# A post-norm transformer layer on one core: weight differences read over four batches instead of three, and the last two normalisations rearranged

### What is the reference?

```python
def _binary_diff_weight(w, base):
    d = w - base
    return base + jnp.mean(jnp.abs(d)) * jnp.sign(d)

# attention, per batch: x is (4, 512, 512), 32 query heads and 8 key heads of 16
q, k, v = rope(x @ Wq.T), rope(x @ Wk.T), x @ Wv.T
logits  = where(causal, q @ k.T * 0.25, finfo.min)
x = layernorm(x + (softmax(logits) @ v) @ Wo.T)
# feed-forward, F = 1792: W1, W2, W3 = _binary_diff_weight(w, mean_w) of each pair
x = layernorm(x + (silu(x @ W1.T) * (x @ W3.T)) @ W2.T)
```

### Which lines change?

The 42 weight pairs go over steps of all four batches: five steps in batches 0 and 1 (steps 1, 2, 5, 6, 7), six in batch 2 (1, 2, 4 to 7) and five in batch 3 (1 to 5), two pairs a step as before. The coefficients are formed at step 6 of batch 3, and the load of batch 3's rows moves from step 1 to step 6. In the last iteration of the feed-forward part the accumulation of batches 2 and 3 gives row sums too; ScalarE squares the rows less their mean and sums them, in place of the batch statistics on VectorE. Means, variances and scales get a second set of buffers. ScalarE normalises batch 0, tiles 2 and 3 of batch 1 and tile 3 of batch 3; VectorE normalises tiles 0 and 1 of batch 1, all of batch 2 and tiles 0 to 2 of batch 3. The stores wait accordingly, and the last four go out in the order 0, 1, 3, 2.

```diff
...
 CO_LOAD = (0, 9)
+CO_STEPS = ((1, 2, 5, 6, 7), (1, 2, 5, 6, 7), (1, 2, 4, 5, 6, 7), (1, 2, 3, 4, 5))
+COEF_STEP, COEF_AT, MEANS_AT = 6, 6, 2
 X_LOAD = (0, 6)
...
+def coefficient_steps():
+    work, later = {}, {}
+    steps = [(b, st) for b in range(B) for st in CO_STEPS[b]]
+    for i, (b, st) in enumerate(steps):
+        work[b, st] = 2 * i
+        if i + 1 < len(steps):
+            at = steps[i + 1]
+            if at[0] * NKV + at[1] > b * NKV + st + 1:
+                at = divmod(at[0] * NKV + at[1] - 1, NKV)
+            later[at] = 2 * i + 3
+    return work, later
+CO_WORK, CO_LATER = coefficient_steps()
 def uses(prev, cur, nxt):
...
             order.append(("turn", st))
-        if st == 3 and cur and not nxt:
-            order.append(("coef", st))
         if OUT_STEP <= st < NKV - 1 and prev:
             order.append(("out", st))
+        if st == COEF_STEP and cur and not nxt:
+            order.append(("coef", st))
     return {what: n for n, what in enumerate(order)}
...
         asum = top.enter_context(nc.sbuf_tensor("asum", [P, 3, NCO], F32))
-        few = top.enter_context(nc.sbuf_tensor("few", [P, 7, QT], F32))
+        few = top.enter_context(nc.sbuf_tensor("few", [P, 11, QT], F32))
         csum, coef, sd, mean, shift, rs, expo = (few[:, n] for n in range(7))
+        of_batch = [(mean, sd, rs, shift), tuple(few[:, n] for n in range(7, 11))]
         onesf = top.enter_context(nc.sbuf_tensor("onesf", [P, P], F32))
...
                                 stacks(tile, b + (who == "nxt"), r + b * N_ROPE, 2)
-                            if sec.cur and not sec.nxt and st == 1:
+                            if sec.cur and not sec.nxt and st == COEF_STEP:
                                 sp.wait_ge(co_abs, 3 * NCO + 2)
...
                     for b in range(B - 1):
-                        sp.wait_ge(normed, (b + 1) * QT)
+                        if b < 2:
+                            sp.wait_ge(normed, QT + 2 * b)
+                        if b:
+                            sp.wait_ge(normed_late, 4 * b - 2)
                         sp.dma_start(out[b], y[:, b * QT:(b + 1) * QT, :]).then_inc(stored, 16)
-                    for n in range(2):
-                        for done, count, t in ((normed, (B - 1) * QT, n), (normed_late, 0, n + 2)):
-                            sp.wait_ge(done, count + n + 1)
-                            sp.dma_start(out[B - 1, :, t, :], y[:, (B - 1) * QT + t, :]).then_inc(stored, 16)
+                    for t, done, count in ((0, normed_late, 7), (1, normed_late, 8), (3, normed, 7), (2, normed_late, 9)):
+                        sp.wait_ge(done, count)
+                        sp.dma_start(out[B - 1, :, t, :], y[:, (B - 1) * QT + t, :]).then_inc(stored, 16)
                     sp.wait_ge(stored, (B - 1 + QT) * 16)
...
                                 remainder(r)
-                            if sec.nxt and st:
-                                diff(b, 2 * st - 2)
+                            if (b, st) in CO_WORK:
+                                diff(CO_WORK[b, st])
                             t = sec.tile(st, 5)
...
                                 low(r)
-                            if sec.nxt and st:
-                                diff(b, 2 * st - 1)
+                            if (b, st) in CO_WORK:
+                                diff(CO_WORK[b, st] + 1)
                             if t and st != OUT_STEP:
...
                     for b in range(B):
+                        mean_b, sd_b, rs_b, shift_b = of_batch[b % 2]
                         pool.wait_ge(var2_out, b + 1)
-                        pool.tensor_tensor(rs[:], sd[:], expo[:], ALU.pow).then_inc(std2_out, 1)
+                        pool.tensor_tensor(rs_b[:], sd_b[:], expo[:], ALU.pow).then_inc(std2_out, 1)
                         pool.wait_ge(std2_out, b + 1)
-                        pool.tensor_tensor(shift[:], mean[:], rs[:], ALU.mult).then_inc(shift2_out, 1)
-                        if b == 0:
+                        pool.tensor_tensor(shift_b[:], mean_b[:], rs_b[:], ALU.mult).then_inc(shift2_out, 1)
+                        if b == 1:
                             low_h(2)
...
-                    def std(b):
+                    def squares(b):
+                        col = b % 2 * 2 + 1
+                        for t in range(QT):
+                            if b == 3:
+                                act.wait_ge(squared, t + 1)
+                            act.wait_ge(mean2_out, (b - 2) * QT + t + 1)
+                            act.activation(Wr[0][:, t % 3, t // 3], y[:, b * QT + t, :], ACT.Square, bias=of_batch[b % 2][0][:, t:t + 1],
+                                           accum_out=bnst[:, t, col:col + 1]).then_inc(squared, 1)
+                    def std(b, tiles):
                         act.wait_ge(shift2_out, b + 1)
-                        for t in range(QT if b < B - 1 else 2):
+                        rs_b, shift_b = of_batch[b % 2][2:4]
+                        for t in tiles:
                             yt = y[:, b * QT + t, :]
-                            act.activation(yt, yt, ACT.Identity, bias=shift[:, t:t + 1], scale=rs[:, t:t + 1]
+                            act.activation(yt, yt, ACT.Identity, bias=shift_b[:, t:t + 1], scale=rs_b[:, t:t + 1]
                                            ).then_inc(normed, 1)
...
                             if last and i == 1:
-                                for done in {0: (), B - 1: (B - 2, B - 1)}.get(b, (b - 1,)):
-                                    std(done)
+                                if b == 1:
+                                    std(0, (0, 1, 2, 3))
+                                if b == 2:
+                                    std(1, (2, 3))
+                                if b > 1:
+                                    squares(b)
+                                if b == B - 1:
+                                    std(b, (3,))
...
-                    def abs_sum(b, c):
-                        act.wait_ge(co_diff, b * NCO + c + 1)
+                    def abs_sum(c):
+                        act.wait_ge(co_diff, c + 1)
                         act.activation(co[:, c % 2, 1], co[:, c % 2, 0], ACT.Abs,
-                                       accum_out=asum[:, b, c:c + 1]).then_inc(co_abs, 1)
-                    def load_co(b, c):
-                        act.wait_ge(co_abs, b * NCO + c + 1)
-                        act.dma_start(co[:, c % 2], wall[b, c]).then_inc(co_in[c % 2], 16)
-                    def load_behind(c):
-                        if c + 2 < 3 * NCO:
-                            load_co((c + 2) // NCO, (c + 2) % NCO)
+                                       accum_out=asum[:, c // NCO, c % NCO:c % NCO + 1]).then_inc(co_abs, 1)
+                    def load_co(c):
+                        act.wait_ge(co_abs, c + 1)
+                        act.dma_start(co[:, c % 2], wall[c // NCO, c % NCO]).then_inc(co_in[c % 2], 16)
...
                                     exp_unit(g, n)
-                                if n == CO_LOAD[0] and (sec.nxt and st > 1 or sec.cur and sec.prev and st == 0):
-                                    load_behind(b * NCO + (2 * st - 3 if st else -1))
-                                if n == CO_LOAD[1] and sec.nxt and st:
-                                    load_behind(b * NCO + 2 * st - 2)
+                                if n == CO_LOAD[0] and (b, st) in CO_LATER:
+                                    load_co(CO_LATER[b, st])
+                                if n == CO_LOAD[1] and (b, st) in CO_WORK and CO_WORK[b, st] + 2 < 3 * NCO:
+                                    load_co(CO_WORK[b, st] + 2)
                                 if n in FIRST_CO and not sec.prev and st == 0:
-                                    load_co(0, FIRST_CO.index(n))
+                                    load_co(FIRST_CO.index(n))
                                 if sec.cur and sec.prev and (st, n) == X_LOAD:
...
                                     middle(r)
-                                if n in ABS_AT and sec.nxt and st:
-                                    abs_sum(b, 2 * st - 2 + ABS_AT.index(n))
+                                if n in ABS_AT and (b, st) in CO_WORK:
+                                    abs_sum(CO_WORK[b, st] + ABS_AT.index(n))
                                 if not sec.cur and (st, n) in TURN_X1:
...
+                    def accumulate_sums(n, b):
+                        mean_b = of_batch[b % 2][0]
+                        col = b % 2 * 2
+                        dve.wait_ge(normed, QT + b % 2 * 2)
+                        for t in range(QT + 1):
+                            if t < QT:
+                                yt = y[:, b * QT + t, :]
+                                dve.wait_ge(y_done, n * QT + t + 1)
+                                dve.wait_ge(y_free, n * QT + t + 1)
```

(56 more changed lines are left out.)

### What does the profiler show before the change?

How to read it: one execution, slowest core, us unless ns; L and a number is a source line. 1 busy time by engine, 2 the same in 40 slices (tenths; PEclk the granted TensorE clock), 3 DMA queues, 4 the chain that set the end, 5 groups by cost and what they waited for, 6 DMA issues and landing times.

```text
span 950.1 us, 15560 instructions
## 1 busy us (share of the span) xinstructions
PE 877.4 (92%) x5186; PEld 617.6 (65%) x5186; DVE 707.3 (74%) x1875; ACT 339.5 (36%) x669; POOL 276.4 (29%) x338
## 2 busy tenths in 40 slices
PE   4489979899989999998999999999999999999993
PEld 3245545455545555554777888888888888888882
DVE  8587848777676688767668877787787778777776
ACT  3147747656574565656411111111111111111114
POOL 2355635745375443322141011101101110110012
PEclk9689989999998999998999999999999999999997
DMA  7947875865895765611221101101110111010004
GB/s 209 140 123 181 189 193 160 173 159 151 198 191 131 167 149 143 156 49 48 71 120 67 51 17 67 66 7 59 66 66 0 66 66 55 11 66 1 0 1 177
DMA packets 49691, 95.27 MB, mean 100 GB/s; under 512 B 11424, under 2 KB 25760, under 8 KB 48608
## 3 DMA queue, kind: packets, MB, share of 16 engines
q1 hardware_dynamic: 42720, 68.96, 27.3%
q10 hardware_dynamic: 6912, 25.56, 10.3%
HBM read 66.45 MB, written 14.02 MB: 85 GB/s over the span
## 4 chain that ended last, share of the span: by engine, by line
PE 73%; DVE 13%; DMA 6%; issue 2%; ACT 2%; SPq 1%; POOL 1%; ACTq 0%; DVEq 0%; POOLq 0%
PE PS L1126 19%; PE PS L1127 18%; PE PS L1128 18%; PE PS L1237 6%; PE PS L1265 5%; DVE masked L955 5%; PE PS L1254 5%; PE PS L1256 2%; DMA Qs<-mT 2%; DMA o_dram<-Oe 1%; DMA Qs<-parts 1%; DMA Qs<-masked 1%; DVE rp L947 1%; DVE y L853 1%; ACT y L668 1%
## 5 line engine op out<-in xcount | busy, mean ns | idle before, releaser
L955 DVE CUSTOM_DVE_ANT_0 masked<-PS,mkw 128x384 bf16<-128x384 f32 (+3 forms) x512 | 225.9, 484 | 90.6 <-PE PS L1237 89.6
L710 ACT ACTIVATE Pt<-PS 128x512 f32<-128x512 f32 (+1 forms) x352 | 188.0, 560 | 149.4 <-PE PS L1256 148.4
L1126 PE MATMUL PS<-XH,WH 128*128 128x512 f32 x448 | 175.0, 391 | 1.6 <-DVE XL L914 1.5
L1128 PE MATMUL PS<-XH,WL 128*128 128x512 f32 x448 | 174.4, 389 | 0.0
L1127 PE MATMUL PS<-XL,WH 128*128 128x512 f32 x448 | 174.3, 389 | 0.0
L1237 PE MATMUL PS<-Ks,Qs 96*128 96x384 bf16 (+3 forms) x512 | 133.1, 314 | 36.8 <-DVE negM L955 21.5
L662 ACT ACTIVATE sg<-PS 128x512 f32<-128x512 f32 x56 | 33.6, 600 | 366.3 <-PE PS L1128 366.3
L1254 PE MATMUL PS<-Qs,Ks 99*128 99x256 bf16 (+3 forms) x512 | 140.3, 308 | 7.1 <-DMA Qs<-mT 7.0
L543 POOL TENSOR_TENSOR Wr<-Wr 128x512 f32<-128x512 f32 x42 | 54.1, 1316 | 307.2 <-DMA Wr<-wall 307.2
L853 DVE TENSOR_TENSOR y<-PS,y 128x512 f32<-128x512 f32 x224 | 139.3, 680 | 0.0
L1237 PEld LDWEIGHTS PS<-Ks,Qs 96*128 96x128 bf16 x512 | 41.4, 100 | 109.2 <-DVE negM L955 61.5
(11 more groups left out here) (115 smaller groups left out, 1235.7 us busy)
## 6 DMA issues: line engine op xcount, KB each, us to landing
y<-wall ACTq DMA_DIRECT2D x42, 512.0 KB, 5.4
Wr<-wall SPq DMA_DIRECT2D x42, 512.0 KB, 4.7
Qs<-parts SPq DMA_DIRECT2D x90, 128.0 KB, 5.1
o_dram<-Oe SPq DMA_DIRECT2D x32, 256.0 KB, 3.5
Oc<-o_dram SPq DMA_DIRECT2D x16, 256.0 KB
Inv<-inv_dram SPq DMA_DIRECT2D x16, 256.0 KB
xraw<-xt SPq DMA_DIRECT2D x14, 256.0 KB, 5.4
y<-x ACTq DMA_DIRECT2D x3, 1024.0 KB, 5.6
```

Source lines behind the costliest of these rows:

```text
L710: act.activation(Pt[t][:, h:h + m, :], PS[:, BANKS_P2[(g[0] * NU + n) % 3], 0:m * w].rearrange("p (m w) -> p m w", m=m), ACT.Exp, scale=SC ...
L955: least = dve.tensor_tensor_reduce(masked[:, (g[0] * NU + n) % 2, i * w:(i + 1) * w], bank, mkw[:, S - w:S], -1.0, -MASKED, ALU.add, ALU.m ...
L1126: pe.matmul(dst, stH, moH, start=(k == 0), stop=False)
L1128: return pe.matmul(dst, stL, moH, start=False, stop=(k == n - 1))
```

### What were the times without the change?

| what | value |
|---|---|
| median of 3 runs | 947.07 us (946.88 to 948.54) |
| the profiled execution: time, span | 951.91 us, 950.1 us |
| TensorE busy, share of the span | 877.4 us, 92% |
| VectorE busy | 707.3 us, 74% |
| ScalarE busy | 339.5 us, 36% |
| GpSimd busy | 276.4 us, 29% |
| chain that ended last | TensorE 73%, VectorE 13%, DMA 6% |
| mean granted TensorE clock | 0.971 of full speed |

### What did the forecast say?

TensorE was taken to bound attention and a chain on VectorE the tail; 947.07 us less 1.5 in attention and 1.2 in the tail gave 944.4 us, between 941.4 and 947.6 (faster 0.57, same 0.32, slower 0.11).

### Faster or slower?

About level: a run takes 0.41% less time than it did.

The changed kernel takes 943.72 us (median of 12 runs, 939.83 to 947.73) against 947.41 us before (12 runs): a ratio of 0.9959, 95% interval 0.9942 to 0.9977, so 2.2 to 5.5 us faster. That is more than the medians, because the profiled execution of before took 951.91 us, 4.5 us above its median.

The account below looks back on a forecast made before the run.

Parts of the forecast that it names:

- 1.5 us in attention: Attention: batches 0 to 2 save 2 to 3 us, batch 3 loses about 1; net 1.5 us faster, the less certain term.
- 1.2 us in the tail: VectorE's chain at the end: earlier power, last tiles end near 944.3 instead of 945.54 us; gain 1.2 us.
- this price of batch 3: Attention, batch 3: the ten weight pairs put there cost about 1 us through their new transfers.
- the way named as the strongest against the forecast: Batch 3: ScalarE awaits late weights before absolute sums, TensorE waits a microsecond in each of five steps: 950 us; slower 0.11.
- What batches 0 to 2 give back: Attention, batches 0 to 2: with fewer weight pairs they save some 2 to 3 us, if two thirds of idle excess stays.
- transfers are what attention loses by: Attention: TensorE's one long wait, 5.4 us, is for the row maxima, a small transfer sharing the engines with the weights.
- GpSimd's last power: Tail: batch 3's power starts at about 941.7 instead of 942.71 us, 1.0 us earlier.
- The last accumulation with its sums and means: Tail, VectorE: starts about 934.6 and ends about 938.0 us, with some 0.2 us per mean added.
- the store of batch 2: Tail: issued near 941.4 us; the 1.2 us gain holds if it doesn't delay the last stores.

Follow-up runs that it names:

- the tail alone: Only the last iteration's parts of the diff against the kernel before, coefficient schedule as before, buffers 64 bytes further on: 942.88 us, ratio 0.9954 (0.9933 to 0.9975).

### Why the forecast came out right, and for which reasons

The main cause of the measured gain of 3.7 us is an unforeseen one: the second set of means and scales made a small buffer 64 bytes longer and moved all buffers behind it. With that shift alone the kernel of before took 944.35 us, 4.1 us less (interval 1.8 to 6.3); with the whole change but every buffer at its old address it took 947.87 us, no measurable difference (2.8 us less to 0.7 us more than before). What the diff says it does splits into a tail that gains 2.6 us and a schedule of the coefficient work that takes 0.5 to 2.3 us of it back.

- **The total.** 944.4 us were forecast and 943.72 measured. That the two agree so well is luck. The sum held two terms, 1.5 us in attention and 1.2 us in the tail. The first did not come, the second is half its size, and a third, the shift, is missing; the errors cancel.
- **Attention, forecast 1.5 us faster.** The forecast let batches 0 to 2 give back 2 to 3 us and batch 3 lose "about 1 us" to its new transfers. The step that failed is this price of batch 3. The coefficient work alone, spread over four batches with the old tail and the old addresses, took 949.94 us, 2.3 us slower (0.3 to 4.2). In batch 3 TensorE idles 3.7 us in all five traces with the old schedule and 5.5 to 7.7 us in the three with the new one, 1.7 to 4.0 us more. (The stretch is 94.1 to 95.7 us long against 98.3 to 99.1; the traces differ there in the granted clock too, from 1.00 to 0.97, so the idle time is the better measure.) The forecast saw the DMA engines 0.45 busy there and priced ten more weight pairs at 1 us. The share rose to 0.62 to 0.65, and transfers on which the stage waits came later. With the schedule alone TensorE waited 3.2 us for two transfers of row maxima and 0.9 us for GpSimd, which itself waited 12.1 us for weights; in the change ScalarE waited 3.4 us for a transfer to leave the buffer of a copy, and TensorE then 2.4 us for its exponentials. Of the way named as the strongest against the forecast, ScalarE before its sums, 3.5 us were seen with the schedule alone, but not the microsecond of TensorE in each of five steps.
- **What batches 0 to 2 give back, forecast 2 to 3 us.** Over batches 1 and 2 TensorE idles 18.2 us in the trace of before, and 15.9 and 14.1 us with the new schedule at the same addresses; with the shifted addresses it idles 13.5 to 14.9 us with the old schedule and 12.1 with the new. At either addresses the new schedule idles less, by 1.4 to 4.0 us, which agrees with the forecast. But these are one to three traces of a kind, and the traced run of before was 4.5 us above its median, so the size is not shown.
- **That transfers are what attention loses by** was right. With 15/16 of nearly every coefficient load left out and all instructions kept, the kernel took 938.7 us, 8.0 us less (5.7 to 10.2). But only the weights' bytes were counted; how long each packet of the other copies takes was held fixed, and there the change acted.
- **The tail, forecast 1.2 us faster, measured 2.6.** The order of events came as forecast; the term of VectorE's time was mis-sized. GpSimd's last power, which ends the wait for batch 3's scales, was put 1.0 us earlier and came 2.7 us earlier (9.04 against 11.78 us after the start of GpSimd's last remainder). The last accumulation with its sums and means was put at 3.4 us (934.6 to 938.0) and took 2.75, and so did the one before it: a mean was put at 0.2 us, but takes some 0.07 us of VectorE's order, since its 0.15 us overlap the next pass. Taken for both, this makes about 1.3 of the 1.7 us; the rest was not traced. From the last power to the end of the span it is 7.4 us before and 7.6 after, so the store of batch 2 did not delay the last ones by much. What pays is the statistics, 0.8 us a tile, off VectorE: with the new split of tiles but the statistics kept, the power came 14.04 us after the mark and the tail was 1.6 us longer than before.
- **How the terms add up.** The shift gives 4.1 us alone, 2.8 us by the ratios of the change with and without it (0.9959 and 0.9989), and 1.8 us each in the kernels with the tail alone and with the statistics kept, as what their tails do not account for. The schedule costs 2.3 us alone, 0.5 us by the ratios of the change and of the tail alone (0.9959 and 0.9954), and 1.6 us in the change without the shift, which gains 1.0 us with a tail that gives 2.6. Each of these is uncertain by 2 to 3 us, and they are not independent. The tail's 2.6 us come from the traces; by whole times it is worth 0.3 us (tail and shift against the shift alone) and 3.3 us (change without the shift against the schedule alone), which such noise allows. The means of the estimates are -2.6 for the shift, -2.6 for the tail and +1.5 for the schedule: -3.7 together, against 3.7 us of the medians and an interval of 2.2 to 5.5. So the shift and the tail are of one size as far as is known; the shift is called the main cause because without it tail and schedule leave no measurable gain.

The Trainium skill, "DMA: Bandwidth & Descriptors", section "How a descriptor splits into AXI transactions", says that a transaction must start at a multiple of 256 bytes, so that a descriptor which starts elsewhere is fetched from the multiple below its start. Worked out by its count, as an estimate, a 1024-byte row that starts at 192 modulo 256 takes five transactions instead of four. The direction agrees with the medians here, 80 against 69 ns. That the rule is the reason is not shown: source and target moved together, and neither was moved alone. Nor did every transfer follow it: the 4096-byte packets of the feed-forward part's weights, whose buffers moved from 192 to 0 modulo 256 as well, kept their median of 159 ns.

### What carries over to other kernels?

Before a gain is put down to what a diff does, compare the addresses of the large buffers: a few bytes more in a small buffer ahead of them move the rows of all later copies (here 64 bytes, worth 1.8 to 6.3 us), and a kernel of the old order with the new addresses, timed beside one of the new order with the old addresses, settles it. DMA engines that are half idle on average are no free room for more loads, if the transfers that the stage waits for share them. Differences of traces are better read from the idle time of the engine that bounds a stage than from the stage's length, where the granted clock differs between the traces. On a chain of one vector engine at the end of a kernel, take off what another, idle engine can do, and price the small operations that remain by their place in the order, not by their length.

### What did the runs show of the hardware?

- The time of a 1024-byte packet, most of them copies of `parts` into `Qs`, depends on where the rows start: median 80 ns in all four kernels with `Qs`, `Ks` and `parts` at 192 modulo 256, 68 to 69 ns in all four with them at 0. The medians of packets of 2048 and 4096 bytes did not change (84 and 159 ns in all), though most of the buffers that they touch moved too.
- Adding and also summing in one pass costs VectorE little more than adding. From the first of four additions of 128x512 elements in a row to the next instruction behind them are 2.40 us in the trace of before (936.68 to 939.08); with four that also give sums, each with 0.08 us for reading the sum and a mean of 0.15 us, 2.75 us in that of the change (928.14 to 930.89).
- Attention of one and the same program varies by microseconds: the kernel before ran between 941.27 and 954.61 us, while the tail came out alike to 0.1 us in all four traces that have it unchanged (19.12 to 19.17 us), and the stretch ahead of it, from the feed-forward part's first sigmoid to the mark, within 1.1 us in all eight (464.7 to 465.8 us). Stages that wait for transfers need several traces before a difference in them is told.
- Some of that goes with TensorE's granted clock. Of the 12 runs of the change, the five with a mean granted clock of 0.975 to 0.977 took 939.83 to 943.02 us, and the six with 0.969 to 0.972 took 943.64 to 947.73 us. The 12 runs of the change without the shift show no such order.
